# A shared memory plan for the attention and feed-forward stages, and feed-forward weights transposed by DMA

### Which function is being tuned?

```python
def cond(x, mask, Wq, Wk, Wv, b):                  # x (16, 256, 512), mask (16, 512)
    Q, K, V = (heads(einsum('oc,bct->bto', W, x)) for W in (Wq, Wk, Wv))   # 16 heads of 16
    att = (einsum('bhqd,bhkd->bhqk', Q, K) / 4 + b[0]) * m + (1 - m) * -1e30
    return einsum('bhqk,bhkd->bhqd', softmax(att), V)   # back to (16, 256, 512)

def ternary_quant(w, g=64):                        # per group of 64, in bf16
    w = w.astype(bfloat16); scale = clip(mean(abs(w_g)), 1e-8)
    return w + (clip(round(w_g / scale), -1, 1) * scale - w)

def ffn(x, w_gate_up, w_proj):                     # (4096, 512), (512, 2048)
    gate, up = split(x @ ternary_quant(w_gate_up).T)
    h = silu(gate) * up
    return rms_norm(h) @ ternary_quant(w_proj).T

out = x + ffn(cond(x, cond_2048, Wq, Wk, Wv, b), w_gate_up, w_proj)
```

### What was edited?

The two stages take their large tiles from one arena with hand-given offsets, so that feed-forward tiles can be filled while attention still runs. The middle block is gone. SyncE loads the weights with transposing DMAs: gate and up tiles 0 to 8 (`EARLY = 9`) and most of the rest in the last batch, the last two up tiles and the last 32 rows of the projection after the last weight store. VectorE (gate) and GpSimd (up) round tiles 0 to 8 into `wgu` at the end of the attention block, VectorE ahead of its last four y tiles; the other seven are rounded in the first feed-forward pair, where ScalarE also rounds the 16 projection tiles. The first pair of y is loaded and split in the attention block. SyncE no longer waits for the last y store at the end of that block.

```diff
+EARLY = 9
@@ SyncE, last batch
                     sp.wait_ge(scored, 2 * UNITS * group)
                     sp.wait_ge(w_out, 16 * CHUNKS * batch)
-                    load_gate_up(0, 0, FT)
-                    load_gate_up(1, FT, 2 * FT - 2)
+                    sp.wait_ge(y_out, 16 * (batch - 1))
+                    load_y(sp, y_d, shared, 0)
+                    turn_gate(0, EARLY)
+                    turn_up(0, EARLY)
                 load_max(group + 2, par, 2)
-                if not last:
+                if last:
+                    turn_gate(EARLY, FT)
+                    turn_up(EARLY, FT - 2)
+                    turn_proj(0, D - 2 * NB)
+                else:
...
             load_max(4 * NB - 1, 1, NG - 1)
             sp.wait_ge(w_out, 16 * CHUNKS * NB)
-            load_gate_up(2, 2 * FT - 2, 2 * FT)
+            turn_up(FT - 2, FT)
+            turn_proj(D - 2 * NB, D)
             sp.wait_ge(y_done, 4 * NB)
             sp.dma_start(y_d[NB - 1].rearrange("(k p) c -> p k c", p=P), y_s[:, :, :]).then_inc(y_out, 16)
-            sp.wait_ge(y_out, 16 * NB)
+            def turn_gate(first, last):
+                sp.dma_start_transpose(gu_n[:, :, P * first:P * last], wgu_d[P * first:P * last, :]).then_inc(gate_in[first], 16)
+            def turn_proj(first, last):
+                sp.dma_start_transpose(p_n[:, :, first:last], wp_d[first:last, :]).then_inc(proj_in[first], 16)
@@ GpSimd, end of the attention block
             split_max(4 * NB - 1)
+            for k in range(KT):
+                rest_y(pool, shared, 0, 0, k)
+            for f in range(EARLY):
+                if f == 0:
+                    pool.wait_ge(up_in[0], 16)
+                if f == 3:
+                    pool.wait_ge(w_out, 16 * CHUNKS * NB)
+                pool.tensor_copy(wgu[:, f, 1, :, :], gu_n[:, :, FF + P * f:FF + P * f + P]).then_inc(up_cast, 1)
@@ VectorE, end of the attention block
+            for k in range(KT):
+                if k == 0:
+                    dve.wait_ge(y_in, 32)
+                    dve.wait_ge(v_ready, 2 * NB)
+                dve.tensor_copy(yh[0][:, k, :], yf[:, k, :]).then_inc(y_lead, 1)
+            for f in range(EARLY):
+                if f == 0:
+                    dve.wait_ge(gate_in[0], 16)
+                    dve.wait_ge(qk_split, 4 * NB - 4)
+                if f == 3:
+                    dve.wait_ge(w_out, 16 * CHUNKS * NB)
+                dve.tensor_copy(wgu[:, f, 0, :, :], gu_n[:, :, P * f:P * f + P]).then_inc(gate_cast, 1)
             for i in range(TT):
                 y_tile(NB - 1, i, ring[i])
@@ the middle block
-                    for k in range(KT):
-                        src = gu_n[:, t // FT, t % FT, P * k:P * k + P] if t < 2 * FT else p_n[...]
-                        last = pe.transpose(banks[t % 4][:, k, :], src, ident_b[:, :])
-                    last.then_inc(turned, 1)
...
@@ ScalarE, first pair
+            def cast_proj(f):
+                if f == 0:
+                    act.wait_ge(proj_in[0], 16)
+                    act.wait_ge(proj_in[D - 2 * NB], 16)
+                if f == FT - 2:
+                    act.wait_ge(y_out, 16 * NB)
+                act.activation(wp[:, f, :], p_n[:, f, :], ACT.Copy).then_inc(proj_cast, 1)
...
                 for f in range(FT):
+                    if first and f < FT // 2:
+                        cast_proj(2 * f)
                     tile(n, f)
+                    if first and f < FT // 2:
+                        cast_proj(2 * f + 1)
                     lead(n, f)
@@ TensorE, first pair
+                        if first:
+                            pe.wait_ge(cast, f + 1)
...
+                if first:
+                    pe.wait_ge(proj_cast, f + 1)
@@ the memory plan (offsets in KB per partition)
+            wgu=at("wgu", [P, FT, 2, KT, P], F32R, 0), wp=at("wp", [P, FT, D], F32R, 64), gu_n=at("gu_n", [P, KT, 2 * FF], BF16, 96),
+            p_n=at("p_n", [P, FT, D], BF16, 128), yf=at("yf", [P, KT, 2 * C], F32, 144),
...
+        probs = at("probs", [P, TT, GH, T], F32, 36)
```

More of the change, by code:

```diff
@@ L14 @@
+from collections import namedtuple
 from contextlib import ExitStack
@@ L107, in last_user @@
             return batch, ORDER[at][0]
+Shared = namedtuple("Shared", "wgu wp gu_n p_n yf yh yl gate_in up_in proj_in gate_cast up_cast y_in y_lead y_split y_out")
 def wait(eng, sem, value, passed=None):
@@ L118, in wait, with attention @@
         eng.sem_inc(passed, 1)
-def attention(nc, x, mask, wq, wk, wv, b, w_gate_up, w_proj, parts_d, bias_d, y_d, wgu_d, wp_d, gu_n, qk_even, gu_in):
+def attention(nc, at, shared, x, mask, wq, wk, wv, b, w_gate_up, w_proj, parts_d, bias_d, y_d, wgu_d, wp_d):
     with ExitStack() as ctx:
+        gu_n, p_n, wgu, yf, yh, yl = shared.gu_n, shared.p_n, shared.wgu, shared.yf, shared.yh, shared.yl
+        gate_in, up_in, proj_in, gate_cast, up_cast = shared.gate_in, shared.up_in, shared.proj_in, shared.gate_cast, shared.up_cast
+        y_in, y_lead, y_split, y_out = shared.y_in, shared.y_lead, shared.y_split, shared.y_out
         def sb(name, shape, dt=F32):
@@ L129, in attention @@
         ident = sb("ident", [P, P])
-        w_h = sb("w_h", [P, 3, CT, C], F32R)
-        w_l = sb("w_l", [P, 3, CT, C], F32R)
-        mask_all = sb("mask_all", [NB, T])
+        w_h = at("w_h", [P, 3, CT, C], F32R, 152)
+        w_l = at("w_l", [P, 3, CT, C], F32R, 160)
+        mask_all = at("mask_all", [NB, T], F32, 158)
         b_col = sb("b_col", [NB, 1])
[L134 to L145, removed]
+        bias_f = at("bias_f", [NB, 2, T], F32, 0)
+        bias_p = at("bias_p", [NB, 2, T], F32R, 4)
+        xs = at("xs", [P, CT, T], F32, 128)
+        xh = at("xh", [P, CT, T], F32R, 132)
+        xl = at("xl", [P, CT, T], F32R, 136)
+        mask_b = at("mask_b", [P, 2, T], F32, 140)
+        qk_f = at("qk_f", [P, 2, T], F32, 8)
+        parts = at("parts", [P, 2, 2, T], F32R, 144)
+        qk = (at("qk_even", [P, 2, HP, T], F32R, 96), at("qk_odd", [P, 2, HP, T], F32R, 168))
+        shift_row = at("shift_row", [2, T], F32, 166)
+        vx = at("vx", [P, 2, TT, NH, 2 * DH], F32, 68)
         neg_max = sb("neg_max", [P, 2, GH * TT])
@@ L148, in attention @@
         max_p = sb("max_p", [GH * TT, 2, P], F32R)
-        probs = sb("probs", [P, TT, GH, T])
+        probs = at("probs", [P, TT, GH, T], F32, 36)
         w_nat = probs[:, 0:3, 0, :].rearrange("p i (k c) -> p i k c", k=CT)
@@ L153, in attention @@
         first_l = [probs[:, i, 3, :].bitcast(F32R) for i in range(4)]
-        av_s = sb("av_s", [P, NG, T])
+        av_s = at("av_s", [P, NG, T], F32, 84)
         rsum = sb("rsum", [P, 2, NH])
[L156 to L160, removed]
+        y_s = at("y_s", [P, TT, C], F32, 92)
+        wf = at("wf", [P, CHUNKS, T], F32, 12)
+        wb = at("wb", [P, CHUNKS, T], BF16, 18)
+        wsign = at("wsign", [P, CHUNKS, T], BF16, 21)
+        wmag = at("wmag", [P, CHUNKS, T], BF16, 24)
         wabs = sb("wabs", [P, CHUNKS, WG])
@@ L163, in attention @@
         wlimit = sb("wlimit", [P, CHUNKS, WG])
-        wbig = sb("wbig", [P, CHUNKS, T], BF16)
-        wq1 = sb("wq1", [P, CHUNKS, T], BF16)
-        wq2 = sb("wq2", [P, CHUNKS, T], BF16)
+        wbig = at("wbig", [P, CHUNKS, T], BF16, 27)
+        wq1 = at("wq1", [P, CHUNKS, T], BF16, 30)
+        wq2 = at("wq2", [P, CHUNKS, T], BF16, 33)
         ring = [ctx.enter_context(nc.psum_tensor(f"ring{i}", [P, T], F32)) for i in range(RING)]
@@ L214, in attention @@
         y_done = sem("y_done")
-        y_out = sem("y_out")
         sp_passed = sem("sp_passed")
@@ L317, in load_qkx, with turn_up @@
                 load_bias(batch, par, g)
-            def load_gate_up(part, t0, t1):
-                sp.dma_start(gu_n[:, t0 // FT, t0 % FT:(t1 - 1) % FT + 1, :],
-                             wgu_d.rearrange("(r p) d -> p r d", p=P)[:, t0:t1, :]).then_inc(gu_in[part], 16)
+            def turn_gate(first, last):
+                sp.dma_start_transpose(gu_n[:, :, P * first:P * last], wgu_d[P * first:P * last, :]).then_inc(gate_in[first], 16)
+            def turn_up(first, last):
+                sp.dma_start_transpose(gu_n[:, :, FF + P * first:FF + P * last], wgu_d[FF + P * first:FF + P * last, :]).then_inc(up_in[first], 16)
+            def turn_proj(first, last):
+                sp.dma_start_transpose(p_n[:, :, first:last], wp_d[first:last, :]).then_inc(proj_in[first], 16)
             def load_max(group, par, g):
@@ L832, in _, with load_y, lead_y, rest_y @@
                 turn_y(i, ring[i])
-def feed_forward(nc, x, y_d, wp_d, out, gu_n, gu_in):
+def load_y(sp, y_d, shared, n):
+    for a in range(2):
+        sp.dma_start(shared.yf[:, :, C * a:C * a + C],
+                     y_d.rearrange("(n a) (k p) c -> n a p k c", a=2, p=P)[n, a]).then_inc(shared.y_in, 16)
+def lead_y(act, shared, n, par, k):
+    if k == 0:
+        wait(act, shared.y_in, 32 * n + 32)
+    act.activation(shared.yh[par][:, k, :], shared.yf[:, k, :], ACT.Copy).then_inc(shared.y_lead, 1)
```

(100 more changed lines are left out.)

### Where does the old version spend its time?

How to read it: one execution, slowest core, us unless ns; L and a number is a source line. 1 busy time by engine, 2 the same in 40 slices (tenths; PEclk the granted TensorE clock), 3 DMA queues, 4 the chain that set the end, 5 groups by cost and what they waited for, 6 DMA issues and landing times. The chain is left out here.

```text
span 1658.8 us, 25066 instructions
## 1 busy us (share of the span) xinstructions
PE 1595.9 (96%) x8524; PEld 986.8 (59%) x8524; DVE 996.3 (60%) x1713; ACT 956.4 (58%) x1873; POOL 662.7 (40%) x682
## 2 busy tenths in 40 slices
PE   5899999999999999999998799999999999999997
PEld 3344444444444444444432688888888888888885
DVE  4688998889888998889894422323232323222232
ACT  2388778777878778777887533334343333333332
POOL 2345654465445554465422132323333232323222
PEclk8699999999999999999998899999999999999998
DMA  6555545664456535564433400101001020201010
GB/s 184 139 134 171 146 130 138 160 175 131 136 147 176 145 116 155 157 163 136 124 88 125 141 2 24 52 26 51 26 28 48 0 76 0 76 0 51 0 51 26
DMA packets 108284, 159.83 MB, mean 96 GB/s; under 512 B 14577, under 2 KB 46065, under 8 KB 108177
## 3 DMA queue, kind: packets, MB, share of 16 engines
q1 hardware_dynamic: 108176, 158.49, 33.9%
HBM read 100.43 MB, written 56.69 MB: 95 GB/s over the span
## 5 line engine op out<-in xcount | busy, mean ns | idle before, releaser
L620 DVE TENSOR_REDUCE neg_max<-ring 128x1 f32<-128x512 f32 x1024 | 647.7, 682 | 104.8 <-PE ring L804 104.6
L517 ACT ACTIVATE probs<-ring 128x512 f32<-128x512 f32 x1024 | 558.8, 594 | 181.2 <-PE ring L777 177.0
L1004 POOL TENSOR_TENSOR ssq<-ssq,sq 128x512 f32<-128x512 f32 x120 | 167.8, 1398 | 451.2 <-ACT sq L1052 451.2
L1080 DVE TENSOR_TENSOR h<-up_ps,silu 128x512 f32<-128x512 f32 x128 | 88.5, 691 | 412.8 <-PE up_ps L1149 344.1
L814 PE MATMUL av_ps<-probs,vx 128*32 128x512 f32 x2048 | 277.7, 615 | 0.2 <-ACT probs L517 0.2
L1050 ACT ACTIVATE hh<-h 128x512 fp32r<-128x512 f32 x128 | 80.9, 632 | 254.2 <-DVE h L1080 254.2
L804 PE MATMUL ring<-qk_even 50*128 50x512 f32 x512 | 203.8, 475 | 16.3 <-DMA qk_even<-parts_d 8.7
L804 PE MATMUL ring<-qk_odd 50*128 50x512 f32 x512 | 202.3, 457 | 3.4 <-ACT probs L517 0.7
L1149 PE MATMUL gate_ps<-yh,wgu 128*128 128x512 f32 x512 | 199.3, 389 | 1.2 <-POOL power L993 1.2
L1137 PE MATMUL out_ps<-wp,hh 128*128 128x512 f32 x512 | 200.1, 391 | 0.4 <-DVE hl L1084 0.4
L1137 PE MATMUL out_ps<-wp,hl 128*128 128x512 f32 x512 | 199.3, 389 | 0.0
(11 more groups left out here) (97 smaller groups left out, 2233.2 us busy)
## 6 DMA issues: line engine op xcount, KB each, us to landing
parts_d<-parts SPq DMA_DIRECT2D x120, 256.0 KB
qk_even<-parts_d SPq DMA_DIRECT2D x128, 128.0 KB
qk_odd<-parts_d SPq DMA_DIRECT2D x128, 128.0 KB
xs<-in_x_dram SPq DMA_DIRECT2D x16, 512.0 KB, 3.8
wf<-in_L_ffn_w_gate_up_dram SPq DMA_DIRECT2D x32, 256.0 KB, 2.8
qk_even<-parts_d SPq DMA_DIRECT2D x128, 64.0 KB
qk_odd<-parts_d SPq DMA_DIRECT2D x128, 64.0 KB
y_d<-y_s SPq DMA_DIRECT2D x16, 512.0 KB, 4.2
```

Of the source, the lines that this page charges most:

```text
L517: act.activation(probs[:, k, 2 * half + odd, :], bank[:, :], ACT.Exp).then_inc(exp_done, 1)
L620: dve.tensor_reduce(out=neg_max[:, par, c:c + 1], in_=bank[:, :], axis=AX.X, op=ALU.max, negate=True).then_inc(max_done, 1)
L1004: pool.tensor_tensor(ssq[:, par, :], ssq[:, par, :], sq[:, f % 2, :], ALU.add).then_inc(ssq_done, 1)
L1080: dve.tensor_tensor(h[:, f % 2, :], up_ps[f % 2][:, :], silu[:, f % 2, :], ALU.mult).then_inc(h_done, 1)
```

### How long did it take before?

| | before |
|---|---|
| median of 3 runs | 1658.87 us |
| profiled execution, its own time | 1660.62 us |
| its span in the trace | 1658.8 us |
| mean granted TensorE clock | 0.977 |
| PE busy | 1595.9 us (96%) |
| DVE busy | 996.3 us (60%) |
| ACT busy | 956.4 us (58%) |
| POOL busy | 662.7 us (40%) |
| HBM read, written | 100.43 MB, 56.69 MB |

### Did it help?

New time over old: 0.9913, so faster.

The changed kernel takes 1644.74 us (median of 4 runs, 1641.26 to 1645.59) against 1657.38 us for the kernel before (4 runs, the three above and one more). The ratio is 0.9913, 95% interval [0.9892, 0.9934]: a gain of 0.9%. The profiled execution took 1645.24 us, with a span of 1643.1 us and a mean granted TensorE clock of 0.976.

What follows compares the result with a forecast made beforehand. TensorE was taken to bound the feed-forward block, so the end moves with its first matmul. The sum was 1658.9 - 22.4 (seam) + 2 (late maxima) + 2 (low clock), about 1640 us, range 1631 to 1668.

Steps and rivals of the forecast that it cites:

- this gain: Seam between attention and feed-forward: 23.6 us leave the path, about 1.2 us stay for one meeting of engines, 22.4 us come free.
- The mis-sized term: End of attention: last two loads of row maxima queue behind 6 MB of transposing DMAs on SyncE; 2 us lost.
- half that rate: SyncE's queue in the last batch: at half of about 250 GB/s, the second maxima load comes some 10 us late.
- The slip of 40 to 50 us: Attention's end, if transposing DMAs run at a quarter of the plain rate or less: maxima and casts wait roughly 90 us.
- The clock term: Start of feed-forward: TensorE's clock may still be low, 2 us taken off the gain.
- The rival named in the prediction: SyncE's queue: transposing DMAs at a quarter rate or less, about 1685 us; chance of slower by over 0.5% was 0.15.

### Why was the prediction right, and which term was mis-sized?

**What decides the time.** The prediction was 1640 us, range 1631 to 1668; the changed kernel took 1644.7 against 1657.4 for the kernel before. It is 0.9% faster because work left the stretch in which no other work could run. Between the last y tile of attention and the first feed-forward matmul, a stretch called the seam here, the kernel before spent 23.62 us, the changed one 1.03 us. The prediction put this gain at 22.4 us, and the traces give 22.6. Its other two terms, 2 us each for late row maxima and for a low clock, measured 5.65 and 1.6 us. Another 0.8 us was lost at the very end, and 1.1 us was gained ahead of the last row maxima. So the terms add up to 18.4 us in the prediction and to 15.7 in the two traces; the medians of the times give 12.6. Undoing single parts lengthens the seam by 2.5 us each: with the wait for the last y store put back the seam was 3.57 us and the kernel took 1647.2 us against 1643.6; with VectorE's nine roundings put behind the last y tiles it was 3.49 us and the kernel took 1647.0. These two differences in time are near the scatter of the runs (the ratios are 0.9929, 0.9926 and 0.9915, each within about 0.002); the seams in the traces carry the point.

**It is the place of the work, not the way of transposing.** With transposing loads alone, and the rounding left between the stages, the kernel took 1657.16 us, ratio 1.0 [0.9986, 1.0014]. TensorE then idled through a seam of 20.85 us, because ScalarE and VectorE still rounded 48 tiles there and waited for the projection's load. That seam is 2.8 us shorter than in the kernel before, and the start and the end of feed-forward lost 3.5 us.

**The mis-sized term: the last maxima behind the weights.** The prediction took off 2 us for a load of row maxima that stands behind 6 MB of weights on SyncE's queue, and held that at about 250 GB/s it would come nearly on time, at half that rate some 10 us late. The second figure does not come out of its own terms: the 6.6 MB of y and weights ahead of the load, from 870.7 us on, would end near 926 us at half the rate, 30 us behind 895.8. The slip of 40 to 50 us that it gave for a quarter of the rate is too small by the same working. The DMA engines did better than that, 290 GB/s in stretches where only transposes run (the GB/s row below), and TensorE still waited 5.01 us; the drain of attention, from the copy of the last maxima to the last y tile, took 30.10 us instead of 24.45 (5.65 more), and its end slipped by 4.6. The step left out what else stood between: the transpose held SyncE until 900.19 us, the y and weight stores took 2.7 us more to issue, and the four pieces of the load another 2.65. All the while the maxima had been ready since 894.96 us. This row of the changed kernel covers 888 to 925 us in 40 slices:

```profile
GB/s 239 291 289 169 143 289 201 214 264 241 291 290 290 290 318 376 354 151 4 9 92 193 140 0 0 0 0 0 0 0 0 18 0 0 0 0 0 0 0 125
```

With the long projection transpose issued behind the stores and the maxima and nothing else altered, that wait vanished, the drain took 23.36 us instead of 30.10, and the kernel took 1635.2 us against 1643.6. In the traces the drain alone is 6.3 to 6.7 us shorter; the rest arose ahead of the edit. The wait itself was 4.4 to 5.0 us in the two traces of the changed kernel. What the drain lost beyond it goes with TensorE's clock, first in the changed kernel and then in the one with the transpose behind the maxima (columns: the window, then busy us of PE, PEld, DVE, ACT and POOL, the granted clock, DMA share, GB/s):

```profile
897.00:907.00 10.00, 4.53 (x20) 1.29 (x16) 2.42 (x4) 3.35 (x7) 6.95 (x10) 0.57 0.86 227
```

```profile
894.00:904.00 10.00, 8.94 (x49) 2.26 (x48) 9.87 (x6) 7.53 (x16) 8.38 (x12) 0.83 0.88 201
```

That the wait brings the low clock is inferred: no run kept TensorE busy through the wait. With the projection brought by a plain DMA of the same bytes, left untransposed, the wait stayed at 4.71 us. The plain load landed in 9.3 us, the transposing one in 9.6:

```profile
DMA to landing us min/median/max: 2.7/6.1/9.6
```

So it is the order and the bytes, not the transposing. The late maxima are not the work of VectorE's early rounding either: it stayed early in the kernel whose drain took 23.36 us.

The Trainium skill, Advanced Engine Details and Errata, X-Bar Transpose (TRN2), says that transposing DMAs are as fast as regular ones and expects 350 to 400 GB/s. The 9.3 and 9.6 us from issue to landing agree with the first half, the rates less so. The rate here, 290 GB/s in the slices above, lies below the second figure; the measurement decides. The plain gate and up loads of the kernel before ran at 339 GB/s and more in the middle of this row (870 to 884 us):

```profile
GB/s 23 10 1 12 0 170 167 231 345 325 377 360 354 383 383 389 374 363 348 351 348 345 351 339 357 345 348 351 348 348 345 348 345 354 345 351 348 290 133 7
```

**The clock term.** The prediction took off 2 us for a TensorE clock that might still be low at the start of feed-forward. The feed-forward part is 2.3 us longer than before. Of that, 1.6 us is its first tile, where the prediction put the loss; that the whole comes so near to 2 is partly luck. The tile takes 5.48 us instead of 3.92; its slow matmuls last 0.63 us instead of 0.39, the lower level of 1.2 GHz. The windows show what went ahead, first in the changed kernel and then in the kernel before (columns as above):

```profile
920.00:925.00 5.00, 2.24 (x17) 2.02 (x18) 2.87 (x10) 0.70 (x2) 0.42 (x3) 1.00 0.07 23
925.00:930.00 5.00, 5.00 (x16) 3.95 (x15) 0.00 (x1) 2.61 (x4) 0.47 (x1) 0.66 0.52 164
```

```profile
920.00:925.00 5.00, 1.81 (x18) 1.81 (x19) 0.69 (x1) 0.91 (x2) 0.50 (x2) 0.50 0.47 150
925.00:930.00 5.00, 4.99 (x62) 4.22 (x61) 4.56 (x8) 4.33 (x8) 0.00 (x0) 0.81 1.10 361
930.00:935.00 5.00, 5.00 (x68) 3.78 (x68) 5.00 (x9) 4.99 (x10) 0.19 (x1) 1.00 0.72 228
```

In the kernel before, TensorE paid this dip while it turned weights (0.50 and 0.81 in the middle block) and was at 1.00 from 930 to 935 us. It dipped again to 0.71 from 935 to 940 us, when it waited for copies, and stood at 0.95 from 940 to 945 us, when the first matmuls began; so its own first tile, 3.92 us, is also above the 3.6 of the later ones. The changed kernel pays the dip in feed-forward's first tile, at a mean of 0.66. The kernel without the wait for the maxima has it too (5.50 us), and the one whose TensorE idled through the middle block has the longest first tile (6.63 us). But the one with the wait for the y store put back, whose seam is 2.5 us longer, has 5.29 us, so a longer idle seam alone does not make the tile longer. That idle time causes the dip is inferred from these rows; no run filled the idle time.

The remaining 0.8 us of the 2.3 is clock too, but at the other end of the kernel: the eight small matmuls that sum the squares take 1.84 us at a granted clock of 0.50, where the kernel before has 1.02 us at 1.00. That is no cost of the new seam. The kernel with only the loads transposed has the slow value as well, and the ones with the wait for the store put back and with the late rounding have the fast one.

**The rival named in the prediction** was transposing at a quarter of the plain rate, with a time near 1685 us. It did not happen: the transposing load of the projection landed in 9.6 us and the plain one in 9.3.

### What carries over to other kernels?

Price a seam between two stages by the time from the last result of one to the first matmul of the next, and ask of each piece in it whether an idle engine could do it earlier: moving it pays, and doing it another way in the same place may pay nothing. When bulk loads are hidden under a stage that still has small loads on its critical path, count everything issued on that queue ahead of each small one, and put the bulk behind the last small one. Here one changed place in the issue order took 6.3 to 6.7 us off the drain of attention, nearly half of the 14.0 us that the whole change had gained (1657.6 to 1643.6).

### What did the runs show of the hardware?

VectorE and GpSimd hold each other up when both round from SBUF to SBUF. VectorE's rounding of a 128x512 bf16 tile took 0.42 us alone (behind the last y tiles), 0.83 us beside GpSimd's roundings in the changed kernel, and once 8.53 us when GpSimd was busy back to back with its subtractions and roundings (in the kernel that issues the long projection transpose behind the last maxima). GpSimd's own roundings took a median of 0.80 us beside VectorE's and 0.61 us without them. Each row gives min, median and max in ns:

```profile
L714 DVE CAST wgu<-gu_n x9: 417/420/421, 922.6 to 925.3; 128x512 fp32r<-128x512 bf16 x9
```

```profile
L712 DVE CAST wgu<-gu_n x9: 419/826/834, 893.2 to 907.9; 128x512 fp32r<-128x512 bf16 x9
```

```profile
L712 DVE CAST wgu<-gu_n x9: 409/415/8532, 890.0 to 903.9; 128x512 fp32r<-128x512 bf16 x9
```

```profile
892.39 4.96 POOL L887 TENSOR_TENSOR yl<-yf,yh 128x512 fp32r<-128x512 f32 x4
897.31 5.08 POOL L500 CAST wgu<-gu_n 128x512 fp32r<-128x512 bf16 x9
```

The Trainium skill, SBUF — State Buffer, SBUF: two separate sides, calls the shared port pair "an exclusive lock, not a bandwidth split". It says that whichever instruction starts first has the pair for its whole length. The 8.53 us agree with the lock in that VectorE's cast ends at 902.7 us, 0.3 us behind the end of GpSimd's row of work. They are longer than one instruction, though: the cast stood through all but the first of GpSimd's 13, of about 1.2 and 0.6 us each. Why it was not let in between two of them is not shown. It cost no time here, as VectorE had 7.7 us to spare ahead of its last y tiles even then.

Behind a plain load of 1.9 MB that SyncE had issued in 0.67 us, the issues that followed got slower: 1.97 us for the y store that takes 0.59 us behind the transposing load of the same weights. A short issue therefore does not mean that the queue is free.
